# An attention and feed-forward block on eight cores: where the warm-up products get their ones, and which queue issues the first loads

## The chip, the cores and the metric

The program runs on all 8 cores of one Trainium2 chip. Each core does the same work on its own two of the sixteen sequences, and no core waits for another. The metric is the device time of the slowest core in microseconds.

## The reference

The block is attention followed by a feed-forward layer, each with a residual and a layer norm behind it, on an input of 16 sequences of 512 tokens with 256 columns. The attention is the linear form: an exponential of q and k after the largest of each head's 16 columns is taken off, and then products without a softmax.

```python
q, k, v = proj(Wq, bq), proj(Wk, bk), proj(Wv, bv)        # x @ W.T + b, 16 heads of 16 columns
q_kern, k_kern = _kernel_exp(q), _kernel_exp(k)           # exp(x - max over the head's columns)
kv = einsum('bhsd,bhse->bhde', k_kern, v)
denom = einsum('bhqd,bhd->bhq', q_kern, sum(k_kern, axis=2)) + 1e-06
y = einsum('bhqd,bhde->bhqe', q_kern, kv) / denom[..., None]
x = _layernorm(x + y @ Wo.T + bo)
h = relu(einsum('bsd,fd->bsf', x, quantize(W1)) + b1)      # weights rounded to -1, 0, 1
x = _layernorm(x + einsum('bsf,df->bsd', h, quantize(W2)) + b2)
```

All inputs are float32.

## The kernel before, in words

Each core holds its whole share in SBUF and there is no loop over tiles of memory: every operand is loaded once, and each engine has its instructions written out in a fixed order, with semaphores between the engines. A sequence (batch b, 0 or 1) is four token tiles j of 128 rows; the 256 input columns are two halves c of 128, since a product sums over 128 partitions at a time.

**The loads.** SyncE issues all thirteen of them one after the other from one list (L212 and on), on one queue. The first two bring the first half c = 0: `lead` is 128 rows of 768 numbers (Wq and Wk for c = 0, and the columns of token tiles 0 and 1 of the first sequence, 384 KB), and `x_rest` is 128 rows of 256 numbers (token tiles 2 and 3 of it, 128 KB). Then come `lead_second` (all of c = 1, 512 KB), `bqk` (the two biases on every partition, 256 KB), `x_second` (the second sequence, 512 KB), and after it the later weights and the residual input. Each load has a semaphore of its own; the first product of a tile waits for it.

**TensorE (PE).** It waits until GpSimd has written a 128 x 128 tile `ones` (`const_set`), and runs 8 products of that tile with itself into a PSUM bank that nobody reads (the warm-up, L375; a float32 product shows as two passes in the trace, so 16 passes). Then it computes q and k of the first sequence: c = 0 for tiles j = 0, 1, 2, 3 and then c = 1 for them, each 128 x 512, so 16 passes. It waits for `s_lead[0]` ahead of the first, for `s_x_rest` ahead of j = 2, and for `s_lead[1]` ahead of c = 1. A tile is whole only after its c = 1 product. The second sequence follows behind `s_xt_second`, tile by tile.

**The stage behind it.** VectorE (DVE) waits for the biases once (`s_w["bqk"]`), then for each of the eight tiles adds them (`qk_add`, L541) and takes the largest of each head (`qk_top`, L546). GpSimd (POOL) takes it off (`qk_less_top`, L716), ScalarE (ACT) takes the exponential (`exp_tile`, L426), and GpSimd sums k over the tiles (`k_over_tiles`, L726). The sum of all tiles is what the next products wait for. The rest (the products with the weights, the normalisations, the quantised feed-forward layers) isn't touched.

**The constants.** Before the engines start on their lists, the program's preamble already writes a column of ones, `const-float32-1.0`, 128 x 1, as one of four such constants (L857), and then all engines pass a barrier. GpSimd's own list begins with `ones`, two halves of `rounder`, two pieces of `stats` and `minus_half`; each raises `const_set` by one.

Of the kernel before, what the change touches and what calls it, by code (L numbers as in the profile page):

```python
# [7 lines left out]
F32 = mybir.dt.float32  # L8
# [5 lines left out]
P = 128  # L14
# [6 lines left out]
WARM_UP = 8  # L21


def attention_ffn_block(nc, x, lead, x_rest, lead_second, bqk, x_second, w1_t, w2_t, wvo_t, consts, bo_b2, out):
# [10 lines left out]
    with ExitStack() as ctx:  # L35
        def sb(name, shape, dt=F32):
            return ctx.enter_context(nc.sbuf_tensor(name, shape, dt))
# [4 lines left out]
        def sem(name):  # L42
            return ctx.enter_context(nc.semaphore(name))
# [3 lines left out]
        CUT = 2 * D + S // 2  # L47
        lead_sb = sb("lead_sb", [P, ND, 2 * D + S])
        bqk_rows = sb("bqk_rows", [P, 2 * D])
# [15 lines left out]
        ones = sb("ones", [P, P])  # L65
# [38 lines left out]
        ps = ctx.enter_context(nc.psum_tensor("ps", [P, 8, 512], F32))  # L104

        WARM = 6
# [12 lines left out]
        s_lead = [sem(f"s_lead{c}") for c in range(ND)]  # L119
        s_w = {n: sem(f"s_{n}") for n in ("bqk", "w1_0", "w1_1", "w2_0", "w2_1", "wvo", "consts", "bo_b2")}  # L120
        s_x = [sem(f"s_x{b}") for b in range(NB)]
        s_x_rest = sem("s_x_rest")
# [84 lines left out]
        @block.sync  # L207
        def _(sp):
            def load(dst, src, signal):
                sp.dma_start(dst, src).then_inc(signal, 16)  # L210

            load(lead_sb[:, 0, 0:CUT], lead, s_lead[0])  # L212
            load(lead_sb[:, 0, CUT:], x_rest, s_x_rest)
            load(lead_sb[:, 1, :], lead_second, s_lead[1])
            load(bqk_rows[:, :], bqk, s_w["bqk"])
            load(xt_second[:, :, :], x_second, s_xt_second)
            load(w1[:, 0, :], w1_t[:, 0, :], s_w["w1_0"])
            load(w1[:, 1, :], w1_t[:, 1, :], s_w["w1_1"])
            load(xs[0][:, :, :], x[0].rearrange("(p j) c -> p j c", j=NJ), s_x[0])
            load(const_cols[:, :], consts, s_w["consts"])  # L220
            load(xs[1][:, :, :], x[1].rearrange("(p j) c -> p j c", j=NJ), s_x[1])
            load(wvo[:, :, :, :], wvo_t, s_w["wvo"])
            for half in range(2):
                rows = slice(half * NF // 2, (half + 1) * NF // 2)
                load(w2[:, rows, :], w2_t[:, rows, :], s_w[f"w2_{half}"])
            load(bo_b2_rows[:, :, :], bo_b2, s_w["bo_b2"])

            sp.wait_ge(res_ready, NJ)
            sp.dma_start(out[0].rearrange("(p j) c -> p j c", j=NJ), xs[0][:, :, :]).then_inc(s_out, 16)
            for j in range(NJ):  # L230
                if j < NJ - 1:
                    sp.wait_ge(res_ready, NJ + j + 1)
                else:
                    sp.wait_ge(last_ready, 1)
                sp.dma_start(out[1].rearrange("(p j) c -> p j c", j=NJ)[:, j, :], xs[1][:, j, :]).then_inc(s_out, 16)
            sp.wait_ge(s_out, 16 * (1 + NJ))

        @block.tensor
        def _(pe):
            def mm(dst, lhs, rhs, start, stop):  # L240
                return nc.tensor.matmul(dst, lhs, rhs, start=start, stop=stop)  # L241
# [6 lines left out]
            def qk_part(b, j, c):  # L248
                part = mm(ps[:, QK[b][j], :], x_cols(b, j, c), lead_sb[:, c, 0:2 * D], c == 0, c == ND - 1)
                if c == ND - 1:  # L250
                    part.then_inc(qk_done, 1)
# [106 lines left out]
            def ffn2(b, j):  # L358
# [11 lines left out]
                                  f == 0 and part is h_hi, f == NF - 1 and part is h_lo)  # L370
                last.then_inc(f2_done, 1)

            pe.wait_ge(const_set, 1)
            for _ in range(WARM_UP):
                mm(ps[:, WARM, 0:P], ones[:, :], ones[:, :], True, True)  # L375

            for c in range(ND):
                pe.wait_ge(s_lead[c], 16)
                for j in range(NJ):
                    if c == 0 and j == NJ // 2:  # L380
                        pe.wait_ge(s_x_rest, 16)
                    qk_part(0, j, c)
# [39 lines left out]
        def _(act):  # L422

            def exp_tile(b, j):
                act.wait_ge(qk_shift, NJ * b + j + 1)
                nc.scalar.activation(qk_exp[b][:, j, :], qk_pre[:, j, :], ACT.Exp).then_inc(exp_done, 1)  # L426
# [64 lines left out]
            def normalise2(b, j):  # L491
# [2 lines left out]
                nc.scalar.activation(xs[b][:, j, :], xs[b][:, j, :], ACT.Identity, scale=rstd2[b][:, j:j + 1],  # L494
                                     bias=shift2[b][:, j:j + 1]).then_inc(res_ready, 1)

            for j in range(NJ):
                exp_tile(0, j)
            exp_tile(1, 0)
# [363 lines left out]
```

## Time and profile before

| | |
|---|---|
| median of 3 runs | 79.78 us (79.73 to 89.68) |
| the profiled execution's own time | 79.69 us |
| its span on the slowest core (core 3) | 77.9 us |
| spans of the eight cores | 77.0 to 77.9 us |
| PE busy, share of the span | 72.0 us, 92% |
| DVE, ACT, POOL busy | 54.5, 41.0, 40.5 us |
| HBM read, written by a core | 5.85 MB, 1.05 MB |

The span goes from the first to the last instruction of a core; the 1.8 us that the time has on top of it lie around the program. PE's busy time counts a pass that runs at half the pace as busy too, so that a full row of PE in the first microseconds doesn't tell whether it gets on. The chain of waits, read with the first microseconds of several cores, does.

### The profile page before, as it was taken

What the parts mean: (1) busy time and instruction counts of PE and PEld (TensorE: products, weight loads), DVE (VectorE), ACT (ScalarE), POOL (GpSimd) and SP (SyncE); (2) the same over time, 40 slices, a digit from 0 to 9 for tenths busy, and PEclk for the clock granted to TensorE, in tenths of its full rate; (3) what the DMA queues carried; (4) which work ended last, traced back from release to release, by engine and by line L of the source; (5) the groups of instructions that cost most, each with busy time, mean ns of one, the idle gap of its engine ahead of it and who ended that gap; (6) DMA issues with size and microseconds to landing.
All of it is one profiled execution on the core that took longest, in us unless ns stands there. A gap on an engine that the chain in (4) does not pass through costs nothing.

```text
span 77.9 us, 1106 instructions; the slowest of 8 cores (77.0 to 77.9 us)
## 1 busy us (share of the span) xinstructions
PE 72.0 (92%) x376; PEld 57.3 (74%) x376; DVE 54.5 (70%) x115; ACT 41.0 (53%) x62; POOL 40.5 (52%) x58
## 2 busy tenths in 40 slices
PE   4999999999999999999999999999999999999600
PEld 4963444443787699989698888888889999999500
DVE  0000069999889979999889999998778096666540
ACT  6000002344499999996929598999274004433320
POOL 3000007899999905214453197560099998544420
PEclk9999999999999999999999999999999999999999
DMA  0799999999930079690000000000009991017211
GB/s 2 251 287 266 366 269 279 300 307 217 311 147 0 0 111 158 104 171 3 4 0 0 0 0 0 8 4 0 0 10 171 166 172 23 8 61 272 71 67 67
DMA packets 4854, 9.07 MB, mean 116 GB/s; under 512 B 368, under 2 KB 3184, under 8 KB 4848
## 3 DMA queue, kind: packets, MB, share of 16 engines
q1 hardware_dynamic: 2736, 6.90, 29.0%
q0 software_dynamic: 2112, 2.10, 18.7%
q8 instruction: 3, 0.05, 0.3%
q14 instruction: 3, 0.02, 0.1%
HBM read 5.85 MB, written 1.05 MB: 89 GB/s over the span
## 4 chain that ended last, share of the span: by engine, by line
PE 69%; POOL 11%; issue 7%; DVE 7%; ACT 2%; POOLq 1%; DVEq 0%
PE ps L241 65%; POOL k_tok L726 6%; POOL qk_pre L716 4%; DVE qk_max L546 3%; DVE qk_pre L541 2%; PE ps L321 2%; PE ps L291 2%; ACT q_t L466 1%; POOLq L35 1%; POOL rstd L772 1%; DVE stats L657 1%; DVE xs L655 1%; DVE xs L665 1%; ACT m L461 0%; POOL shift L777 0%
## 5 line engine op out<-in xcount | busy, mean ns | idle before, releaser
L716 POOL TENSOR_TENSOR qk_pre<-qk_pre,qk_max 128x512 f32<-128x512 f32 x8 | 9.4, 1182 | 11.3 <-DVE qk_max L546 11.3
L241 PE MATMUL ps<-w2q,h_hi 128*128 128x256 f32 x64 | 14.6, 276 | 0.0
L241 PE MATMUL ps<-w2q,h_lo 128*128 128x256 f32 x64 | 14.6, 276 | 0.0
L426 ACT ACTIVATE qk_exp<-qk_pre 128x512 f32<-128x512 f32 x8 | 5.1, 632 | 15.9 <-POOL qk_pre L716 15.7
L541 DVE TENSOR_TENSOR qk_pre<-ps,bqk_rows 128x512 f32<-128x512 f32 x8 | 5.5, 683 | 10.5 <-PE ps L241 10.4
L749 POOL TENSOR_TENSOR h_lo<-qk_pre,h_hi 128x512 fp32r<-128x512 f32 x8 | 11.2, 1811 | 1.9 <-ACT qk_pre L489 1.9
L241 PEld LDWEIGHTS ps<-w2q,h_hi 128*128 128x128 f32 x64 | 12.0, 188 | 0.0
L241 PEld LDWEIGHTS ps<-w2q,h_lo 128*128 128x128 f32 x64 | 12.0, 188 | 0.0
L494 ACT ACTIVATE xs<-xs,shift,rstd 128x256 f32<-128x256 f32 x7 | 4.2, 604 | 11.0 <-POOL shift L777 11.0
L241 PE MATMUL ps<-x_hi,w1q 128*128 128x512 f32 x32 | 9.9, 400 | 0.0
L241 PE MATMUL ps<-x_lo,w1q 128*128 128x512 f32 x32 | 9.6, 391 | 0.0
L241 PE MATMUL ps<-lead_sb 128*128 128x512 f32 x16 | 8.3, 678 | 0.0
L241 PE MATMUL ps<-m,q_t 128*128 128x256 f32 x32 | 7.5, 382 | 0.1
L241 PE MATMUL ps<-qk_exp,xs 128*128 128x256 f32 x32 | 7.4, 382 | 0.0
L486 ACT ACTIVATE h_hi<-ps,const_cols 128x512 fp32r<-128x512 f32 x8 | 5.5, 691 | 3.2 <-PE ps L241 3.1
L772 POOL TENSOR_TENSOR rstd<-mv,minus_half 128x1 f32<-128x1 f32 x8 | 5.0, 621 | 4.3 <-DVE mv L659 4.3
L655 DVE TENSOR_TENSOR xs<-ps,xs 128x256 f32<-128x256 f32 x8 | 3.4, 420 | 5.4 <-PE ps L241 3.5
L241 PE MATMUL ps<-lead_sb,xt_second 128*128 128x512 f32 x16 | 7.0, 592 | 0.0
L241 PEld LDWEIGHTS ps<-x_lo,w1q 128*128 128x128 f32 x32 | 6.0, 188 | 1.3
L641 DVE TENSOR_SCALAR h_hi<-ps,b_neg 128x512 fp32r<-128x512 f32 x8 | 5.9, 743 | 1.4 <-PE ps L241 1.4
L241 PEld LDWEIGHTS ps<-m,q_t 128*128 128x128 f32 x32 | 5.8, 190 | 1.2 <-ACT m L461 0.5
L241 PEld LDWEIGHTS ps<-qk_exp,xs 128*128 128x128 f32 x32 | 5.9, 190 | 1.1 <-ACT qk_exp L426 0.3
(76 smaller groups left out, 131.6 us busy)
## 6 DMA issues: line engine op xcount, KB each, us to landing
w<-w_t SPq DMA_DIRECT2D x4, 512.0 KB, 12.5
xs<-bo_b_rows POOLq DMA_DIRECT2D x4, 512.0 KB, 5.7
xs<-x SPq DMA_DIRECT2D x2, 512.0 KB, 11.9
lead_sb<-lead_second SPq DMA_DIRECT2D x1, 512.0 KB, 5.8
xt_second<-x_second SPq DMA_DIRECT2D x1, 512.0 KB, 7.2
wvo<-wvo_t SPq DMA_DIRECT2D x1, 512.0 KB, 13.1
out<-xs SPq DMA_DIRECT2D x1, 512.0 KB, 2.7
out<-xs SPq DMA_DIRECT2D x4, 128.0 KB, 1.8
```

What stands on the lines that cost most here:

```text
L241: return nc.tensor.matmul(dst, lhs, rhs, start=start, stop=stop)
L426: nc.scalar.activation(qk_exp[b][:, j, :], qk_pre[:, j, :], ACT.Exp).then_inc(exp_done, 1)
L486: nc.scalar.activation(h_hi[b][:, f, :], bank, ACT.Relu, bias=bias)
L494: nc.scalar.activation(xs[b][:, j, :], xs[b][:, j, :], ACT.Identity, scale=rstd2[b][:, j:j + 1], bias=shift2[b][:, j:j + 1]).then_inc(res_ ...
L541: nc.vector.tensor_tensor(qk_pre[:, j, :], ps[:, QK[b][j], :], bqk_rows[:, :], ALU.add).then_inc(qk_added, 1)
L546: nc.vector.tensor_reduce(qk_max[:, j, :], heads(qk_pre[:, j, :]), AX_X, ALU.max).then_inc(qk_maxed, 1)
L641: nc.vector.tensor_scalar(h_hi[b][:, f, :], bank, low, None, ALU.max).then_inc(hhi_kept, 1)
L655: nc.vector.tensor_tensor(xs[b][:, j, :], ps[:, F2[j], 0:D], xs[b][:, j, :], ALU.add).then_inc(r2_done, 1)
L716: nc.gpsimd.tensor_tensor(heads(qk_pre[:, j, :]), heads(qk_pre[:, j, :]), qk_max[:, j, :].unsqueeze(2).to_broadcast([P, 2 * HEADS, HD]), A ...
L726: nc.gpsimd.tensor_tensor(k_tok[b][:, :], before, qk_exp[b][:, j, D:2 * D], ALU.add).then_inc(k_tok_ready, 1)
L749: nc.gpsimd.tensor_tensor(h_lo[b][:, f, :], h_full[:, i % NH, :], h_hi[b][:, f, :].bitcast(F32), ALU.subtract).then_inc(hlo_ready[0], 1)
L772: nc.gpsimd.tensor_tensor(rstd2[b][:, j:j + 1], mv2[b][:, j, 1:2], minus_half[:, 0:1], ALU.pow).then_inc(rstd2_done, 1)
```

## The change

The 8 warm-up products no longer read the tile `ones`, but the preamble's column of ones, read 128 times over through a stride of zero, for both operands; they come ahead of the wait for `const_set`. `lead` is loaded in two halves of 64 partitions, one issued by SyncE and one by ScalarE, that raise the same semaphore, and PE waits for 32 on it. `x_rest` and `bqk` move from SyncE's list to ScalarE's, behind the second half of `lead`. Nothing else is changed.

```diff
-            load(lead_sb[:, 0, 0:CUT], lead, s_lead[0])
-            load(lead_sb[:, 0, CUT:], x_rest, s_x_rest)
+            load(lead_sb[0:P // 2, 0, 0:CUT], lead[0:P // 2, :], s_lead[0])
             load(lead_sb[:, 1, :], lead_second, s_lead[1])
-            load(bqk_rows[:, :], bqk, s_w["bqk"])
             load(xt_second[:, :, :], x_second, s_xt_second)
...
+            full = nc.const_aps.tensor(1.0, [P, P], F32)
+            for _ in range(WARM_UP):
+                mm(ps[:, WARM, 0:P], full, full, True, True)
+
             pe.wait_ge(const_set, 1)
-            for _ in range(WARM_UP):
-                mm(ps[:, WARM, 0:P], ones[:, :], ones[:, :], True, True)
 
             for c in range(ND):
-                pe.wait_ge(s_lead[c], 16)
+                pe.wait_ge(s_lead[c], (32, 16)[c])
...
+            act.dma_start(lead_sb[P // 2:P, 0, 0:CUT], lead[P // 2:P, :]).then_inc(s_lead[0], 16)
+            act.dma_start(lead_sb[:, 0, CUT:], x_rest).then_inc(s_x_rest, 16)
+            act.dma_start(bqk_rows[:, :], bqk).then_inc(s_w["bqk"], 16)
             for j in range(NJ):
                 exp_tile(0, j)
```

SyncE's list from its start, as a difference (`-` before, `+` after); a row is one load, with partitions x numbers:

```order
 L207 UNCONDITIONAL_BRANCH
-L210 DMA lead_sb<-lead 128x768
-L210 DMA lead_sb<-x_rest 128x256
+L210 DMA lead_sb<-lead 64x768
 L210 DMA lead_sb<-lead_second 128x1024
-L210 DMA bqk_rows<-bqk 128x512
 L210 DMA xt_second<-x_second 128x1024
 L210 DMA w<-w_t 128x1024 x2
```

`lead_second` was third on SyncE's queue, behind all of c = 0, and is now second, behind half of `lead`; `x_second` was fifth and is third.

ScalarE's list from its start, in the same form:

```order
 L421 UNCONDITIONAL_BRANCH
+L497 DMA lead_sb<-lead 64x768
+L498 DMA lead_sb<-x_rest 128x256
+L499 DMA bqk_rows<-bqk 128x512
 L426 ACT_TABLE_LOAD
 L426 ACTIVATE qk_exp<-qk_pre 128x512 x6
```

ScalarE had nothing ahead of the load of its table and its first exponential; now it issues three loads ahead of both.

TensorE's list from its start, before, with the semaphores waited for:

```order
L238 UNCONDITIONAL_BRANCH [waits barrier_Pool_Activation_PE_DVE_SP_release]
L241 MATMUL ps<-ones 128x128 [waits const_set]
L241 MATMUL ps<-ones 128x128 x7
L241 MATMUL ps<-lead_sb 128x512 [waits s_lead0]
L241 MATMUL ps<-lead_sb 128x512
L241 MATMUL ps<-lead_sb 128x512 [waits s_x_rest]
L241 MATMUL ps<-lead_sb 128x512
L241 MATMUL ps<-lead_sb 128x512 [waits s_lead1]
```

and after:

```order
L236 UNCONDITIONAL_BRANCH [waits barrier_Pool_Activation_PE_DVE_SP_release]
L239 MATMUL ps<-const-float32-1.0 128x128 x8
L239 MATMUL ps<-lead_sb 128x512 [waits s_lead0,const_set]
L239 MATMUL ps<-lead_sb 128x512
L239 MATMUL ps<-lead_sb 128x512 [waits s_x_rest]
L239 MATMUL ps<-lead_sb 128x512
L239 MATMUL ps<-lead_sb 128x512 [waits s_lead1]
```

The warm-up waits for the barrier alone, the wait for `const_set` moved to the first real product, and the order of the products is the same.

## Rows read from the trace of the kernel before

**Rows 1.** Spans of the cores: us from first to last instruction, mean granted clock.
```profile
core 0: 77.0 us, clock 0.991
core 2: 77.7 us, clock 0.989
core 3: 77.9 us, clock 1.000
```
**Rows 2.** Chain of waits of core 3, in order of time: start us, us, what.
```profile
0.98 9.34 PE ps L241 x26
...
10.42 0.70 DVE qk_pre L541
...
15.60 0.69 POOL k_tok L726
...
48.66 22.88 PE ps L241 x160
```
**Rows 3.** Timeline of core 0: VectorE's first add (start us, us, engine, line, operation).
```profile
9.41 0.69 DVE L541 TENSOR_TENSOR qk_pre<-ps,bqk_rows 128x512 f32<-128x512 f32 x1 [9.41 <-PE ps L241]
```
**Rows 4.** Timeline of core 2: VectorE's first add.
```profile
10.07 0.69 DVE L541 TENSOR_TENSOR qk_pre<-ps,bqk_rows 128x512 f32<-128x512 f32 x1 [10.07 <-PE ps L241]
```
**Rows 5.** Timeline of core 3, its start, and the first exponential.
```profile
0.28 0.10 POOL L857 MEMSET const-float32-1.0<- 128x1 f32 x1
...
0.72 1.28 ACT L426 ACT_TABLE_LOAD   x1 [0.72 <-PEq L857]
...
0.73 0.38 SPq L210 DMA_DIRECT2D lead_sb<-lead  x1
...
0.98 3.78 PE L241 MATMUL ps<-ones 128*128 128x128 f32 x16 [0.98 <-POOL rounder L782]
...
1.16 0.42 SPq L210 DMA_DIRECT2D lead_sb<-x_rest  x1
1.64 0.42 SPq L210 DMA_DIRECT2D lead_sb<-lead_second  x1
2.10 0.43 SPq L210 DMA_DIRECT2D bqk_rows<-bqk  x1
2.57 0.43 SPq L210 DMA_DIRECT2D xt_second<-x_second  x1
...
13.07 0.63 ACT L426 ACTIVATE qk_exp<-qk_pre 128x512 f32<-128x512 f32 x1 [11.06 <-POOL qk_pre L716]
```
**Rows 6.** Timeline of core 3, weight loads of the first products with `lead_sb`.
```profile
5.56 0.33 PEld L241 LDWEIGHTS ps<-lead_sb 128*128 128x128 f32 x1 [0.52 <-issue]
...
6.42 0.33 PEld L241 LDWEIGHTS ps<-lead_sb 128*128 128x128 f32 x1 [0.52 <-issue]
...
7.14 0.19 PEld L241 LDWEIGHTS ps<-lead_sb 128*128 128x128 f32 x1 [0.39 <-issue]
...
7.57 0.19 PEld L241 LDWEIGHTS ps<-lead_sb 128*128 128x128 f32 x1 [0.24 <-issue]
```
**Rows 7.** Timeline of core 2, the same stretch.
```profile
4.90 0.19 PEld L241 LDWEIGHTS ps<-lead_sb 128*128 128x128 f32 x1 [0.24 <-issue]
...
8.83 3.70 PE L241 MATMUL ps<-lead_sb 128*128 128x512 f32 x8 [0.77 <-DMA lead_sb<-lead_second]
```
**Rows 8.** DMA issues of core 3: size, us from issue to landing.
```profile
lead_sb<-lead_second SPq DMA_DIRECT2D x1, 512.0 KB, 5.8
...
lead_sb<-lead SPq DMA_DIRECT2D x1, 384.0 KB, 3.8
...
lead_sb<-x_rest SPq DMA_DIRECT2D x1, 128.0 KB, 3.9
```
**Rows 9.** DMA issues of core 2.
```profile
lead_sb<-lead_second SPq DMA_DIRECT2D x1, 512.0 KB, 7.1
...
lead_sb<-x_rest SPq DMA_DIRECT2D x1, 128.0 KB, 3.1
```
**Rows 10.** DMA issues of core 0.
```profile
xt_second<-x_second SPq DMA_DIRECT2D x1, 512.0 KB, 8.4
```
**Rows 11.** Core 2 by stretch: length, busy PE, PEld, DVE, ACT, POOL; PEclk, DMA share, GB/s.
```profile
2.00:3.00 1.00, 1.00 (x6) 1.00 (x6) 0.00 (x0) 0.01 (x1) 0.00 (x0) 1.00 0.85 323
3.00:4.00 1.00, 1.00 (x7) 1.00 (x6) 0.00 (x0) 0.00 (x0) 0.00 (x0) 1.00 0.57 182
...
6.00:7.00 1.00, 1.00 (x3) 0.38 (x2) 0.00 (x0) 0.00 (x0) 0.00 (x0) 1.00 0.88 234
```
**Rows 12.** Timeline of core 3, a load that GpSimd issues later.
```profile
25.91 1.46 POOL L734 DMA_DIRECT2D xs<-bo_b_rows  x1
```

## The prediction

> **What bounds the kernel now.** I read the cores first, then the chain of waits of the slowest, then the first ten microseconds of a few cores, since the change touches nothing behind them. The cores end between 77.0 and 77.9 us, though all do the same work [rows 1]. The chain of core 3 says where they can differ: PE until VectorE's first add at 10.42, then VectorE and GpSimd until the sum of k over the tiles, then PE nearly to the end [rows 2]. So everything behind hangs on when VectorE makes its first add. Set beside the spans this holds closely: core 0 adds first at 9.41 and ends at 77.0 (67.6 later), core 2 at 10.07 and 77.7 (67.6), core 3 at 10.42 and 77.9 (67.5) [rows 1 to 4]. My sum is therefore: time = 79.69 (the profiled execution's own, 0.09 under the median of the runs) + how much later the latest core's first add comes than 10.42.
>
> Two different things set that add. On **core 3** it is PE's pace. The granted clock is written as 1.00 all through, but the same 128x512 passes start 0.86 apart up to 6.42 and 0.43 apart from 7.14 on [rows 6]: they run at the lower of the two levels, 1.2 GHz, and then at 2.4 GHz, with the turn near 7.0. The engine had been busy since 0.98 by then [rows 5]. On core 2 the passes are 0.43 apart from the start [rows 7], so its turn came before 4.9. There the add is set by **a landing**: PE has done its eight c = 0 passes, sits idle 0.77, and goes on at 8.83, when `lead_second` has come (issued 1.64, 7.1 on its way, 8.7) [rows 5, 7, 9]. From 8.83 to the add at 10.07 are 1.24.
>
> **The warm-up.** It starts at 0.98, released by GpSimd, while ScalarE and SyncE are off at 0.72 and 0.73 [rows 5]. Its operand is now written at 0.28, ahead of the barrier, so it starts at about 0.73: 0.25 earlier, and its 16 passes of 3.78 end at 4.51 and not at 4.76. Does that move the add? Only on a core like core 3, and half at most by each of two ways. A pass that starts earlier while the pace is low gains half of what it starts earlier, 0.12. If the turn comes 0.25 earlier too, that is another 0.12; it may as well stay where it is. So 0.12 to 0.25 on such a core, and nothing on one like core 2. Whether a read through a stride of zero has another price isn't seen anywhere in this trace; the nearest row is the warm-up itself, 3.78, and an excess would be hidden up to the landing of `lead` (0.73 + 3.8 = 4.53) [rows 5, 8]. I take none. The wait for `const_set`, moved to the first product, was met at 0.98: nothing.
> The Trainium skill (TensorE: Matmul & The Clock Gate, What's actually happening) says that the turn doesn't count matmuls and varies with where the first of them falls against a clock of the chip's own that no kernel resets. By that rule a start 0.25 earlier brings the turn forward on a few cores and leaves it on the others. The turns before 4.9 on core 2 and near 7.0 on core 3, behind the same start, agree.
>
> **The first load in halves.** SyncE issued all 128 rows in 0.38 and they landed 3.8 after the issue began [rows 5, 8]. Issuing was 0.38 of that, and is still at the front of each half's way. ScalarE passes the barrier at 0.72, so its half starts as soon as SyncE's, if its issue costs what SyncE's does, 0.38 to 0.43. No row has an issue by ScalarE; from above it is bounded by the slowest that the trace has, 1.46 by GpSimd [rows 12], which would put the second half 1.1 later; from below by an issue half as long, a gain of 0.2. I take SyncE's price, as both take the same kind of instruction: the landing of `lead` is unchanged. The three issues keep ScalarE 1.3 (4.4 by GpSimd's price) ahead of its table load of 1.28; its first exponential comes at 13.07 after 11.06 of idle time, so this costs nothing either way [rows 5].
> The Trainium skill (DMA: Bandwidth & Descriptors, Rules for kernel authors) advises against two transfers to disjoint halves of the partitions, since both spread over the same 16 engines and only take turns. By that rule the halves bring nothing, and the sum is left as it is.
>
> **What moves past what.** This is the term that I think decides. Before, one queue brought 384 KB `lead`, 128 KB `x_rest`, 512 KB `lead_second`, 256 KB `bqk`, in that order. Now SyncE's queue is half of `lead`, `lead_second`, `x_second`, and ScalarE's is half of `lead`, `x_rest`, `bqk`. If the 16 DMA engines take a row of each queue in turn, the halves of `lead` finish together, and then 128 rows of `x_rest` alternate with 128 rows of `lead_second`: `x_rest`, which landed at 1.16 + 3.1 = 4.3 on core 2, is complete only when 1,024 KB have moved, about when `lead_second` is, at 8.7 [rows 5, 9]. And PE needs it ahead of j = 2: it does four passes and stands idle, where before it stood idle after eight. From the wait's end to the add it then has 4 x 0.43 = 1.72 more to do than it had, 1.24 + 1.72 = 2.96. With a start at 8.83 the add of core 2 would be at 11.79. From that I take off two things. The last row of `x_rest` has its turn one row of `lead_second` earlier: 4 KB at a sixteenth of 234 GB/s [rows 11] is 0.28. And two queues may fill gaps that one leaves: the DMA share between 2 and 4 us is 0.85 and 0.57 [rows 11], so up to 0.58 of those two; I take 0.4. The add comes at 11.79 - 0.28 - 0.4 = 11.11, which is 0.69 past 10.42. `bqk` by the same turns alternates with `x_second` and comes no later than that does: on core 0 that was 2.57 + 8.4 = 10.97 [rows 5, 10], just under the same 11.1, so it adds nothing to the sum but would hold the add there if `x_rest` were early. What was hidden and no longer is: the landing of `x_rest` had 4 passes (1.7 to 3.4) of cover ahead, and `bqk` had all 8 rows of `x_second` behind it.
>
> **The sum.** The latest core's add moves from 10.42 to about 11.1; the gain of the earlier start lies on cores that now wait for a landing anyway. 79.69 + 0.69 = 80.38; I forecast **80.3 us**, a little under it because the landings differ from core to core (core 3 has `lead_second` at 1.64 + 5.8 = 7.4 [rows 5, 8]) and one as late as core 2's need not come in each run. Without the two deductions it is 79.69 + 1.37 = 81.06.
>
> **The rivals.**
> - **The order of landing stays, and the earlier start is left over** (faster, but within 2%). If an engine takes all of a load's rows before it looks at the other queue, and ScalarE's loads come up first, `x_rest` still precedes `lead_second`. Then core 3 gains 0.12 to 0.25, and 0.1 more if the halves land earlier, until core 2's 10.07 is the latest: 79.34 to 79.57, middle 79.45. For it: both engines are off within 0.01 of each other [rows 5]. Against it: SyncE has nothing else to do, and with its loads up first the same habit puts the whole of `lead_second` ahead of `x_rest`, which is the forecast again.
> - **Turns by bytes.** `x_rest` then lands after 640 KB, not late, but `lead_second` has the 256 KB of `bqk` ahead of it: 256 KB at 234 to 323 GB/s [rows 11] are 0.8 to 1.1, core 2's add goes to 10.9 to 11.2, and the time to 80.2 to 80.4. Another mechanism with the forecast's number; I count it with it.
> - **The pace turns later** (slower by over 2%). A core whose pace hasn't doubled when PE runs dry behind its fourth c = 0 pass might turn only later. The turns of core 2 and core 3 are at least 7.0 - 4.9 = 2.1 apart behind one start [rows 6, 7], so I put it at 2 to 3 later; at half the pace that costs half, 1.0 to 1.5, on top of 11.1: 81.4 to 81.9. It decides when PE's idle time starts before the turn. Against it: on a core that is still slow, four passes of 0.86 from 4.5 last until 7.9, and by then all turned.
> - **The change doesn't do what it says**: the warm-up starts no earlier, for instance since PE itself leaves the barrier late. 79.6 to 79.8 with the order kept, and the forecast unchanged without it.
>
> **How the numbers follow.** The late landing, by either kind of turn, 0.55; the order kept, 0.30; something between, where both effects nearly cancel (79.6 to 80.0), 0.09; the late turn 0.05; more than 2% faster 0.01, as nothing in the rows could give 1.6 us. Two per cent, 1.6 us, is about what a measurement of this kernel tells from no change. The likeliest case has 79.9 to 81.1 by itself. The range goes from 79.3 (order kept, all gains) to 81.1 (no deduction) and leaves out the late turn and the ends of the others. Within 2% is nearly all of it: 0.93; faster 0.01; slower 0.06.
>
> **What would show it.** In the profile of the changed kernel: the warm-up's first pass at 0.7 (right) or 0.98 (wrong). On some cores a wait of PE for DMA `x_rest` after four passes, ending between 7 and 8.7 (right), or none, with the wait for `lead_second` still the only one (the order kept). A first add of VectorE released by DMA `bqk` would say that the biases were the later one. ScalarE's issues at 0.4 each from 0.72; at 1 or more, `lead` is what is late. The latest first add plus 67.5 must give the span: if it doesn't, a stage behind was touched and the whole reading is wrong.

## The result and the profile after

The change makes the kernel slower: 82.98 us median of 6 runs (82.02 to 91.57) against 79.92 of 6 runs of the kernel before, a ratio of 1.033 with a 95% interval of 1.0303 to 1.0357, which is 2.6 us. I had forecast 80.3 within 79.3 to 81.1. The profiled execution took 83.86 us and is one that the comparison leaves out, since one core alone (core 4) was far behind; the runs it keeps lie at 82.02 to 82.48, with slowest spans of 80.2 to 80.7. So core 4 is read below as the worst case, and the other seven cores as the common one.

The spans of the cores, us from first to last instruction and mean granted clock, answer to [rows 1]:

```profile
core 0: 79.3 us, clock 0.996
core 1: 79.6 us, clock 0.991
...
core 4: 82.1 us, clock 0.979
```

The chain of waits of core 4, start us, us, what, answers to [rows 2]:

```profile
0.74 0.57 ACTq L497
...
1.34 8.46 DMA lead_sb<-x_rest
...
9.84 4.55 PE ps L239 x6
...
14.50 0.70 DVE qk_pre L544
```

The chain no longer begins with PE but with a transfer: PE stands and waits for `x_rest` until 9.84. From the first add at 14.50 to the end of the span are 67.6, as before (67.5 to 67.6 there), so nothing behind the add has changed and the whole loss lies ahead of it. The timeline of core 4 there (start us, us, engine, line, operation), beside [rows 5]:

```profile
0.73 0.55 SPq L210 DMA_DIRECT2D lead_sb<-lead  x1
...
0.74 0.57 ACTq L497 DMA_DIRECT2D lead_sb<-lead  x1
0.77 3.51 PE L239 MATMUL ps<-const-float32-1.0 128*128 128x128 f32 x16 [0.77 <-PEq L860]
...
1.34 0.83 ACTq L498 DMA_DIRECT2D lead_sb<-x_rest  x1
...
2.20 0.45 ACTq L499 DMA_DIRECT2D bqk_rows<-bqk  x1
...
4.88 1.96 PE L239 MATMUL ps<-lead_sb 128*128 128x512 f32 x4 [0.60 <-DMA lead_sb<-lead]
...
9.84 6.68 PE L239 MATMUL ps<-lead_sb 128*128 128x512 f32 x11 [3.01 <-DMA lead_sb<-x_rest]
...
10.89 0.33 PEld L239 LDWEIGHTS ps<-lead_sb 128*128 128x128 f32 x1 [0.33 <-issue]
11.75 0.33 PEld L239 LDWEIGHTS ps<-lead_sb 128*128 128x128 f32 x1 [0.52 <-issue]
```

Four things stand in it. The warm-up starts at 0.77 and no longer at 0.98. The issues of the two halves take 0.55 and 0.57, where SyncE issued the whole load in 0.38. PE is idle 0.60 ahead of `lead` and 3.01 ahead of `x_rest`. And behind that second wait the passes, 0.43 apart before it, are 0.86 apart from 10.89 on. The same core by stretch (length, busy time of PE, PEld, DVE, ACT, POOL, then the granted clock, DMA share, GB/s) shows the fall:

```profile
10.00:10.70 0.70, 0.70 (x2) 0.33 (x3) 0.00 (x0) 0.00 (x0) 0.00 (x0) 1.00 0.93 342
...
11.00:12.00 1.00, 1.00 (x3) 0.48 (x2) 0.00 (x0) 0.00 (x0) 0.00 (x0) 0.50 0.84 258
12.00:14.10 2.10, 2.10 (x3) 0.75 (x3) 0.00 (x0) 0.00 (x0) 0.00 (x0) 0.50 0.94 276
14.10:15.00 0.90, 0.90 (x3) 0.38 (x2) 0.50 (x1) 0.00 (x0) 0.00 (x0) 0.98 1.01 322
```

The clock is granted at 1.00 (2.4 GHz) up to 10.7, at 0.50 (1.2 GHz) from 11.0 to 14.1, and then at 0.98. The engine had been idle from 6.8 to 9.8.

On **core 1** it is another place. PE waited 0.52 for `lead`, hardly at all for `x_rest`, and yet adds first at 12.15. Its weight loads:

```profile
6.88 0.33 PEld L239 LDWEIGHTS ps<-lead_sb 128*128 128x128 f32 x1 [0.52 <-issue]
7.87 0.29 PEld L239 LDWEIGHTS ps<-lead_sb 128*128 128x128 f32 x1 [0.65 <-DMA lead_sb<-x_rest]
8.59 0.33 PEld L239 LDWEIGHTS ps<-lead_sb 128*128 128x128 f32 x1 [0.43 <-issue]
9.44 0.33 PEld L239 LDWEIGHTS ps<-lead_sb 128*128 128x128 f32 x1 [0.52 <-issue]
10.15 0.19 PEld L239 LDWEIGHTS ps<-lead_sb 128*128 128x128 f32 x1 [0.38 <-issue]
```

They stay about 0.86 apart until 9.44: the turn to the full pace came near 10, 3 us later than the latest of the kernel before [rows 6]. The profile writes the granted clock of this stretch as 1.00 all the same, as it did for the slow passes of core 3 before; a late turn is read here, and in all that follows, from the spacing of the passes alone. Core 6 did the same. And on cores 2, 3, 5 and 7 VectorE had its products and waited for the biases. On core 2:

```profile
11.97 0.69 DVE L544 TENSOR_TENSOR qk_pre<-ps,bqk_rows 128x512 f32<-128x512 f32 x1 [11.97 <-DMA bqk_rows<-bqk]
```

Before, the same row said PE [rows 4]. The DMA issues of core 2 (size, us from issue to landing), beside [rows 9]:

```profile
lead_sb<-lead_second SPq DMA_DIRECT2D x1, 512.0 KB, 5.9
...
bqk_rows<-bqk ACTq DMA_DIRECT2D x1, 256.0 KB, 9.8
...
lead_sb<-lead SPq DMA_DIRECT2D x1, 192.0 KB, 3.0
...
lead_sb<-lead ACTq DMA_DIRECT2D x1, 192.0 KB, 4.2
...
lead_sb<-x_rest ACTq DMA_DIRECT2D x1, 128.0 KB, 7.3
```

ScalarE's half of `lead` comes 1.2 after SyncE's, `lead_second` now lands ahead of `x_rest`, and `bqk` is last. How the two queues share the engines is in the queue rows of core 4 by the microsecond (q1 is SyncE's, q10 ScalarE's: packets, MB, share of 16 engines). From 2 to 3:

```profile
q1 hardware_dynamic: 74, 0.19, 60.2%
q10 hardware_dynamic: 25, 0.08, 35.2%
```

from 4 to 5, when `x_rest`, issued by 2.17, is next on ScalarE's queue:

```profile
q1 hardware_dynamic: 64, 0.25, 142.4%
q10 hardware_dynamic: 1, 0.00, 0.3%
```

and from 6 to 7:

```profile
q1 hardware_dynamic: 53, 0.18, 61.5%
q10 hardware_dynamic: 93, 0.09, 38.5%
```

From 4 to 5 it is one packet against 64, and SyncE's queue gets all; from 6 to 7 both move, ScalarE's with half of the bytes of the other. So `x_rest` starts late and then shares. Neither of the prediction's orders, rows in turn or whole loads in turn, fits this cleanly. Nor do two queues move more: from 2 to 9 us this core got 1.78 MB, in the kernel before 1.84.

So there are three candidates for the loss: `lead` late with an idle PE whose pace turns late or falls, `x_rest` late, `bqk` late. The experiments ran on four chips (1 to 4, 5 to 8, 9 to 12 and 13 to 15 on one each), on which the kernel before has medians of 81.3 to 81.5 us; each is compared with it there. Microseconds in an expectation are on the first chip's scale of 79.9, so they are held against the ratio.

### The profile page after: what moved, and what is told of

It is laid out like the page before. It is cut to its first block, busy times and chain, and to the rows that moved or that the text cites. A ratio compares the mean times of both kernels' runs of the same rounds, so it can differ in the third digit from the quotient of the medians.

```text
span 82.1 us, 1108 instructions; the slowest of 8 cores (78.6 to 82.1 us)
## 1 busy us (share of the span) xinstructions
PE 72.8 (89%) x376; PEld 57.2 (70%) x376; DVE 54.5 (66%) x115; ACT 40.9 (50%) x62; POOL 40.5 (49%) x58
## 4 chain that ended last, share of the span: by engine, by line
PE 59%; DMA 10%; POOL 10%; issue 7%; DVE 7%; ACT 2%; POOLq 1%; ACTq 1%; DVEq 0%
PE ps L239 56%; DMA lead_sb<-x_rest 10%; POOL k_tok L729 5%; POOL qk_pre L719 4%; DVE qk_max L549 3%; DVE qk_pre L544 2%; PE ps L319 2%; PE ps L289 2%; ACT q_t L466 1%; POOLq L35 1%; ACTq L497 1%; POOL rstd L775 1%; DVE stats L660 1%; DVE xs L658 1%; DVE xs L668 1%
## 5 line engine op out<-in xcount | busy, mean ns | idle before, releaser
L239 PE MATMUL ps<-lead_sb 128*128 128x512 f32 x16 | 9.1, 720 | 3.6 <-DMA lead_sb<-x_rest 3.0
L752 POOL TENSOR_TENSOR h_lo<-qk_pre,h_hi 128x512 fp32r<-128x512 f32 x8 | 11.2, 1815 | 1.9 <-ACT qk_pre L489 1.9
L239 PEld LDWEIGHTS ps<-lead_sb 128*128 128x128 f32 x16 | 3.4, 225 | 8.6 <-issue 4.8
```

Of the source, the lines that this page charges most:

```text
L752: nc.gpsimd.tensor_tensor(h_lo[b][:, f, :], h_full[:, i % NH, :], h_hi[b][:, f, :].bitcast(F32), ALU.subtract).then_inc(hlo_ready[0], 1)
```

## The experiments

**1. The warm-up alone** (`warm_only`). The change's warm-up, the loads of before.

```diff
+            full = nc.const_aps.tensor(1.0, [P, P], F32)
+            for _ in range(WARM_UP):
+                mm(ps[:, WARM, 0:P], full, full, True, True)
+
             pe.wait_ge(const_set, 1)
-            for _ in range(WARM_UP):
-                mm(ps[:, WARM, 0:P], ones[:, :], ones[:, :], True, True)
```

> The warm-up alone as in the change (column of ones through a stride of zero, ahead of the wait); all loads as before. Theory 1 (the loss is x_rest landing behind lead_second, and what TensorE's pace does after the idle time): nothing of the loss is here; the warm-up starts at 0.77 instead of 0.98 and ends 0.2 earlier, and the time is 79.6 to 79.9, ratio 0.997 to 1.001. Theory 2 (an earlier end of the warm-up leaves the engine idle for longer ahead of lead, 0.6 to 1.5 us in the changed kernel, and the pace turns later for it): the loss or a part of it is here, 80.5 or more, and some core has its passes 0.86 apart beyond 8 us.

Measured: ratio 0.9987 (0.9962 to 1.0011). The 0.21 us earlier start is real and worth nothing that can be measured, and it costs nothing either while `lead` is whole and early.

**2. The loads alone** (`loads_only`): the change with the warm-up of before put back.

> The loads alone as in the change (halves of lead, x_rest and bqk on ScalarE's queue); the warm-up as before. Theory 1: the whole loss, 82.0 to 82.9, ratio 1.025 to 1.04, with x_rest landing 6.5 to 8.5 after its issue and a wait of TensorE for it after four passes on nearly every core. Theory 2: less than half of the loss, 80.0 to 81.0.

Measured: 1.0208 (1.0159 to 1.0258), below theory 1's band, which the interval only touches, and more than theory 2 allows: most of the loss, not all. Cores 1 and 6 had their turn at 9.4 and 9.6 behind 0.58 and 0.75 of idle time ahead of `lead`, and `bqk` released the first add on the six others. On the slowest core of this execution, core 2, it was `bqk` alone, and no late turn:

```profile
13.77 0.69 DVE L542 TENSOR_TENSOR qk_pre<-ps,bqk_rows 128x512 f32<-128x512 f32 x1 [13.77 <-DMA bqk_rows<-bqk]
```

**3. `x_rest` back on SyncE's queue** (`x_rest_on_sp`).

```diff
             load(lead_sb[0:P // 2, 0, 0:CUT], lead[0:P // 2, :], s_lead[0])
+            load(lead_sb[:, 0, CUT:], x_rest, s_x_rest)
             load(lead_sb[:, 1, :], lead_second, s_lead[1])
...
-            act.dma_start(lead_sb[:, 0, CUT:], x_rest).then_inc(s_x_rest, 16)
```

> The changed kernel with x_rest back on SyncE's queue, directly behind SyncE's half of lead and ahead of lead_second; the other half of lead and bqk stay on ScalarE's. Theory 1: x_rest lands by 5.5 us, no core waits for it, and most of the loss is gone: 79.8 to 80.6; what is left is the later landing of lead's second half (4.7 to 5.9 in the changed kernel against 4.0 to 4.9 before). If it is the halves that cost (theory 3), the loss stays above 1.5 us: 81.4 or more.

Measured: 1.0186 (1.0116 to 1.0255): my theory 1 fell. `x_rest` landed at 5.1 to 6.2 and no core waited for it, and yet 1.5 us of the change's 2.6 stayed. The trace shows what is left, on core 7:

```profile
0.77 3.75 PE L240 MATMUL ps<-const-float32-1.0 128*128 128x128 f32 x16 [0.77 <-PEq L860]
6.04 8.18 PE L240 MATMUL ps<-lead_sb 128*128 128x512 f32 x14 [1.52 <-DMA lead_sb<-lead]
...
9.58 0.34 PEld L240 LDWEIGHTS ps<-lead_sb 128*128 128x128 f32 x1 [0.52 <-issue]
10.20 0.19 PEld L240 LDWEIGHTS ps<-lead_sb 128*128 128x128 f32 x1 [0.28 <-issue]
```

PE was idle 1.52 ahead of `lead` and stayed at the lower pace until about 10. Cores 1 and 3 did the same behind 0.82 and 1.02, with first adds at 11.96 to 12.62; the other five, turned by 6.5, added at 9.96 to 10.36, two of them behind 0.87 and 0.88 of idle time. One late core of eight is enough to set the time.

**4. Fillers in the wait for `x_rest`** (`fill_the_wait`): 8 more warm-up products between tile 1 and tile 2.

> The changed kernel with 8 more warm-up products between tile 1 and tile 2 of the first half, where TensorE stood idle 0.3 to 3.0 us for x_rest; nothing else. It tells apart the two parts of the loss. If the fall or the late turn of TensorE's pace is a part of it (core 4 of the changed kernel ran at half the pace from 10.7 to 14.1 us behind 3.0 us of idle time, cores 1 and 6 turned near 10), the passes behind the wait are 0.43 apart on every core and the time falls by 0.5 to 1.0, to 81.0 to 82.0. If the wait for the landing is all of it, the time stays at 82.5 or gets longer by what the fillers hold up (a core at the lower pace takes 3.5 us for them): 82.4 to 83.5.

Measured: 1.0424 (1.0343 to 1.0504), which is 83.3 on the first chip's scale, in the second band: slower, by what the fillers hold up. It does not show that the pace has no part, since a core that hadn't waited long, or was at the lower pace, would pay for all 8 fillers; no usable trace shows which it was. The profiled execution took 422 us, with PE far below its pace throughout; no other execution did, nothing here explains it, and I read nothing from that trace.

**5. Idle time ahead of `lead`, and nothing else** (`short_warm_up`): the kernel before with `WARM_UP = 5`.

> The kernel before with 5 warm-up products instead of 8; all loads as before. It adds nothing but idle time of TensorE ahead of lead: the warm-up ends near 3.3 and lead lands at 4.0 to 4.9, 0.7 to 1.6 us later, as the changed kernel has it (0.2 to 1.5). Pace theory (idle time ahead of the first product can put the turn to the full pace off to 9 to 10.5 us, on one to three cores of eight, as in the three kernels with halves): the slowest core gets 1.0 to 2.0 later, ratio 1.010 to 1.025. If only the landings cost, the ratio is 1.000 within 0.003.

Measured: 1.0206 (1.0169 to 1.0243), as the pace theory had it and as much as the change's loads cost. No load is touched; the products that are left out are the idle time. On core 4 (`lead` at 4.1):

```profile
0.98 2.50 PE L241 MATMUL ps<-ones 128*128 128x128 f32 x10 [0.98 <-POOL rounder L782]
4.20 10.12 PE L241 MATMUL ps<-lead_sb 128*128 128x512 f32 x16 [0.71 <-DMA lead_sb<-lead]
...
9.48 0.34 PEld L241 LDWEIGHTS ps<-lead_sb 128*128 128x128 f32 x1 [0.52 <-issue]
10.30 0.19 PEld L241 LDWEIGHTS ps<-lead_sb 128*128 128x128 f32 x1 [0.48 <-issue]
```

Seven of the eight cores turned at 8.3 to 10.8, each behind 0.54 to 1.25 of idle time; the one with 0.36 turned at 6.3.

**6. The idle time filled** (`long_warm_up`): `x_rest_on_sp` with `WARM_UP = 11`.

> The kernel with halves of lead on two queues and x_rest on SyncE's (x_rest_on_sp), with 11 warm-up products instead of 8: they end near 5.9 at the lower pace, so that TensorE isn't idle ahead of lead (5.2 to 5.9 there). Pace theory: no core turns later than 7.2, first adds at 10 to 11.2, and 0.5 to 1.5 of the 1.5 that x_rest_on_sp lost come back: ratio 1.003 to 1.012. If the turn isn't tied to the idle time, some cores still turn at 9 to 10.5 and the ratio stays at 1.018 or more.

Measured: 1.0066 (1.0039 to 1.0093), from 1.0186. No core turned after 6.6. Core 7 again:

```profile
0.77 5.04 PE L240 MATMUL ps<-const-float32-1.0 128*128 128x128 f32 x22 [0.77 <-PEq L860]
5.74 7.35 PE L240 MATMUL ps<-lead_sb 128*128 128x512 f32 x16
```

It does more work than experiment 3, and this core ends 2.0 us sooner (span 79.9 against 81.9); by the ratios, each against the kernel before on its own chip, it is 1.0.

**7. Both halves on SyncE's queue** (`halves_on_sp`): the kernel before with `lead` in two loads, one behind the other.

> The kernel before with lead in two halves of 64 partitions, both issued by SyncE, the rest of the order as before. If it is the second queue that makes lead late (its half waits its turn behind SyncE's, and lead_second's rows run beside it), lead lands at 4.2 to 5.0, 0.1 to 0.4 later for one more issue of 0.4, and the ratio is 1.000 to 1.008. If halves are late by themselves, lead lands at 4.9 to 5.9 again, some cores turn late, and the ratio is 1.015 or more.

Measured: 1.0064 (1.003 to 1.0097), from the three of seven runs that had no core far behind. The other four took 83.17 to 83.73 with one core at 81.4 to 81.9, in the profiled one a late turn near 10 behind 0.69 of idle time. A late turn is what this case is about; so 1.0064 is the lower edge, and the median of all seven, 83.17 against 81.34, is 1.022. `lead` is as late as with two queues: all eight cores waited for it, and PE began its products at 4.86 to 5.93, where the kernel before had begun by 4.94. So halves are late by themselves, as the expectation's second case had it. The issues say a part of it. On core 7, both halves by SyncE:

```profile
0.73 1.16 SPq L210 DMA_DIRECT2D lead_sb<-lead  x2
```

A half costs 0.55 or more to issue even when no other engine issues anything, against 0.38 for the whole.

**8. `lead` whole, `x_rest` and `bqk` on ScalarE's queue** (`lead_whole`).

> The changed kernel with lead whole on SyncE's queue again, x_rest and bqk on ScalarE's, lead_second right behind lead on SyncE's. If an engine takes whole loads in turn, x_rest (first on its queue now) runs beside or ahead of lead, lands by 5.5, and lead is later by at most the 128 KB, 4.3 to 5.2; bqk runs ahead of lead_second, which comes at 7.5 to 9.0. The ratio is 1.000 to 1.012, the upper part where a core turns late. If SyncE's loads always go first, x_rest lands at 7 to 8.5 again and the ratio is 1.010 to 1.02, without late turns.

Measured: 1.0264 (1.0223 to 1.0305), above both bands. `x_rest` and `bqk` came early (4.4 to 6.6, 8.3 to 9.4), but `lead` at 4.1 to 6.1. Core 4, with `lead` at 4.1, added at 8.97, the earliest of any kernel here; core 5, with 1.91 of idle time, fell back to half the clock:

```profile
7.50:10.90 3.40, 3.40 (x5) 1.33 (x4) 0.00 (x0) 0.00 (x0) 0.00 (x0) 0.51 0.99 240
```

and added at 12.64. Its issues, whole loads by two engines at once:

```profile
0.73 0.38 SPq L210 DMA_DIRECT2D lead_sb<-lead  x1
0.73 0.41 ACTq L497 DMA_DIRECT2D lead_sb<-x_rest  x1
```

So it is not the issuing side by side that made 0.38 into 0.55, but the half.

**9. The same with `WARM_UP = 11`** (`lead_whole_long`).

> lead_whole with 11 warm-up products instead of 8. There the cores without a late turn added first at 9.0 to 10.2, which is earlier than before, and two turned or fell late behind 0.6 and 1.9 us of idle time. With the idle time filled (lead at 4.1 to 6.1) the late turns go and the slowest first add is 10.2 to 10.9: ratio 0.998 to 1.006. If the longer warm-up costs a core with an early lead as much as it saves (its products end at 5.9 at the lower pace, lead at 4.4), the ratio is 1.005 to 1.01. Without a cure it stays at 1.02 or more.

Measured: 1.0098 (1.0068 to 1.0128). This is the second of the three cases: no late turn, but `lead` at 6.4 on the slowest core, and its add at 11.18.

**10. The whole change with `WARM_UP = 11`** (`change_long_warm_up`).

> The changed kernel with 11 warm-up products instead of 8 (to about 5.9 at the lower pace); nothing else. It leaves the late landings of x_rest (7.3 to 9.8 in the changed kernel) and of bqk (10.9 to 12.0), and takes the idle time ahead of lead away. If the late landings alone were the loss, the ratio stays at 1.025 to 1.033. If the turn is the other part, no core turns at 9 to 10.5 for want of work ahead of lead, first adds lie at 11 to 12 with bqk or x_rest behind them, and the ratio is 1.008 to 1.018. A core may still fall behind a long wait for x_rest; that would show as a stretch at half the granted clock after 7 us.

Measured: 1.0128 (1.0092 to 1.0164). No core turned late or fell; first adds at 10.98 to 12.86, five of eight released by `bqk` (11.2 to 12.0), and the latest on the core whose `x_rest` came at 9.8. That is about the price of the late `x_rest` and `bqk`, with the pace cured: 1.0 us.

**11. One more warm-up product, the loads of before** (`warm_only_9`).

> The warm-up through the stride of zero, as in warm_only, with 9 products instead of 8, all loads as before. They end at 5.0 at the lower pace, against 4.76 before and 4.55 in warm_only, and lead lands at 3.7 to 4.9. Idle time ahead of lead is gone on every core; but a core whose pace turns late now starts lead 0.25 later than before. Between the two: ratio 0.997 to 1.003. More than 1.004 would say that a warm-up that is 0.25 too long costs as much as it saves.

Measured: 0.9983 (0.9963 to 1.0002): the lowest of all, and not told apart from the kernel before.

**12. `bqk` alone on ScalarE's queue**, `WARM_UP = 10` (`bqk_on_act`).

> The warm-up through the stride of zero with 10 products, lead and x_rest as before on SyncE's queue, bqk alone on ScalarE's. Second load of the other queue beside lead: bqk's rows take turns with lead's, so lead lands 0.3 to 1.0 later (4.4 to 5.5), as in lead_whole with x_rest; lead_second lands as before or up to 0.5 earlier. Ratio 1.000 to 1.008. If bqk waits behind lead, lead lands as before and the ratio is 0.997 to 1.002.

Measured: 1.0345 (1.0296 to 1.0394), far above both cases of the expectation and the worst by load order alone. `lead` is whole, first on its queue and issued in 0.38, and comes late. Core 3:

```profile
lead_sb<-lead SPq DMA_DIRECT2D x1, 384.0 KB, 5.9
bqk_rows<-bqk ACTq DMA_DIRECT2D x1, 256.0 KB, 6.2
...
6.75 4.51 PE L240 MATMUL ps<-lead_sb 128*128 128x512 f32 x6 [2.08 <-DMA lead_sb<-lead]
```

A load nobody needs before 9 lands with the one that everybody waits for. `lead` came at 4.8 to 7.0; three other cores added at 11.6 to 11.8 behind it, at the full pace, so here a part of the loss is the plain delay.

**13 to 15. The change, its loads, and its halves, side by side.** `halves_two_queues` is the change with `x_rest` and `bqk` back on SyncE's queue in the old order.

> The changed kernel itself, beside the two others on one chip. It measured 1.033 on the first chip, and its loads alone (loads_only) 1.021 on the second. If the earlier end of the warm-up (4.55 instead of 4.76) adds to the idle time ahead of lead and with that to the late turns, it is slower here than loads_only_again by 0.3 to 1.0 us: 1.025 to 1.035 against 1.018 to 1.025. If the difference is the chip's, the two agree within 0.003.

> loads_only once more, beside change_again: 1.018 to 1.026 by both theories.

> The changed kernel with x_rest and bqk both back on SyncE's queue in the old order; only the second half of lead stays on ScalarE's. x_rest lands by 5.6 and bqk by 9.5, so what is left is the late landing of lead (4.6 to 5.9) and the late turns behind it. Theory: first adds of 9.8 to 10.7 where the pace turned by 7, 11.5 to 13 where it didn't, and a ratio of 1.008 to 1.02, most of it from one or two late cores. If the halves on two queues were innocent, lead lands by 4.9 and the ratio is under 1.003.

Measured: the change 1.0297 (1.0194 to 1.04), its loads alone 1.0209 (1.0121 to 1.0297), the halves on two queues 1.0249 (1.02 to 1.0298). The last is above its band and is the finding: halves of `lead` are enough for a loss as large as that of all the moved loads. The three intervals overlap, so what `x_rest` and `bqk` add to it isn't told from these three. The landings on core 0:

```profile
lead_sb<-lead SPq DMA_DIRECT2D x1, 192.0 KB, 3.7
lead_sb<-lead ACTq DMA_DIRECT2D x1, 192.0 KB, 4.3
lead_sb<-x_rest SPq DMA_DIRECT2D x1, 128.0 KB, 4.2
```

`lead` is whole at 0.73 + 4.3 = 5.0, PE idle 0.69, the turn at 9.5, the first add at 11.96. Two other cores were as late. Whether the earlier end of the warm-up adds to it (1.030 against 1.021) stays open: the intervals overlap.

## Why the prediction was wrong, step by step

- **What bounds the kernel** (the latest first add plus 67.5): right. 14.50 + 67.6 = 82.1 on core 4, and within 0.1 of 67.5 on six of the other seven (68.2 on core 5). In the profiled executions on the other chips it is 67.4 to 69.9.
- **The warm-up**: start at 0.77, forecast 0.73; the gain of 0.12 to 0.25 couldn't be measured (0.9987). The stride of zero has no price: 3.75 for the 16 passes against 3.78.
- **The first load in halves** is the step that failed. I priced it at nothing, on SyncE's 0.38 per issue. A half took 0.55 to issue, and, more than that, one half landed up to 1.5 after the other, so that `lead` was whole at 4.5 to 5.8 where it had been at 4.0 to 4.9. With both halves on SyncE's queue it was as late (experiment 7), so the second queue isn't the reason; why halves land late stays open beyond their issues. Even then I would have priced the delay as a delay. What it costs is the idle time: over 0.5 us without work ahead of `lead`, and a core may stay at the lower pace until 8.3 to 10.8. I had written that the turn could come earlier or stay; it comes later. Experiment 5 shows that price without any load moved, experiment 6 the way back, and `halves_two_queues` that halves alone lose about 2.0 us of the 2.4 that the change loses beside it.
  Idle time is not all of it. Over the 16 profiled executions that can be read, the kernel before and the change included, 22 of 128 cores kept the lower pace until 8.3 to 10.8, and each had been idle 0.52 to 1.52 ahead of `lead`; but 34 cores that had been idle 0.52 to 1.91 there were at the full pace by 7.7, many of them since their warm-up. No core that was idle for less, and didn't run dry again before its turn, turned that late.
  The page TensorE: Matmul & The Clock Gate of the Trainium skill (What's actually happening) says the turn depends on where the first matmul falls against a clock that no kernel resets. By it turns scatter from core to core, and they do: behind 0.6 to 0.9 of idle time some cores turned near 4 and others near 10. The page puts the scatter at half a microsecond either way; here it is several, and the measurement decides.
- **The Trainium skill's rule on halves** (DMA: Bandwidth & Descriptors, Rules for kernel authors: two transfers to disjoint halves of the partitions only take turns, don't bother). I took it to mean no gain and no loss. The traces agree with no gain; the loss is measured here, 1.0249.
- **What moves past what**: right in kind. `x_rest` lands behind `lead_second`, at 7.8 to 9.8 where I took 8.0, and PE waits behind its fourth pass on five cores (0.30 to 3.01). The order by rows in turn was wrong, and the order by whole loads (SyncE's first), which I had put as the forecast again, only in part right: the queues share from 5 on. The size was short: `x_rest` landed up to 9.8, beyond my undiscounted 8.7, since I took its bound from one core's landing of one run. The first deduction rested on the order by rows, the second on a gap that two queues don't fill (1.78 MB against 1.84). In place of my 0.69 the late landings cost about 1.0 (experiment 10).
- **`bqk` adds nothing**: wrong. It landed at 10.9 to 12.0, not by 10.97, and released the first add on four cores.
- **The rivals**: the one slower by over 2% got 0.05. It named the right kind of loss (a core at the lower pace for 2 to 3 us longer) at the wrong wait, and its 81.4 to 81.9 is short of the 82.0 to 82.5 measured. On core 4 the lower pace did come behind the wait for `x_rest`, but as a fall and not as a late turn: I had argued for cores that are still slow, without asking about cores that are already fast. "Turns by bytes" ends at 80.5 by its own numbers, not 80.4, which changes nothing.
- **The range** ended at 81.1, the sum of one mechanism. It held no price for a late `lead` at all, though I had the bound of 1.1 in hand.

## What to carry to other kernels

A warm-up is only as good as the work that follows it at once. Before moving the first load, compare its landing with the end of the warm-up on every core; half a microsecond of idle time between them can cost two on the slowest core, and more than one core of eight will show it. A second queue added no bandwidth in the first microseconds, and `bqk` alone on it made the first load later than 4.9 on seven of eight cores, `x_rest` and `bqk` on three, though nobody needed them yet. Splitting the first load made it late too, on one queue as on two. So put what is needed first alone at the head of one queue, and size the warm-up to its latest landing.

## What the runs showed of the hardware

- A clock already granted in full fell back to half behind idle times of 3.01 us in the changed kernel, 1.91 in `lead_whole` and 2.08 in `bqk_on_act`. Behind 2.31 in `change_long_warm_up` it didn't, so not always.
- A load of 64 partitions took longer to issue than one of 128 with twice the bytes: 0.54 to 0.57 against 0.37 to 0.38, on SyncE alone as beside ScalarE. The load issued right behind it took 0.55 to 0.58 instead of 0.42 on SyncE, and 0.71 to 0.84 on ScalarE.
- Two queues whose loads are issued together weren't served evenly. With equal halves of `lead`, ScalarE's landed 0.8 to 1.5 after SyncE's on seven of eight cores of the changed kernel (on core 6 it was the other way, 3.8 against 5.0).
- The chips differ. On the four of the experiments the granted clock averaged 0.76 to 0.88 from 15 to 27 us on cores 0, 2, 4 and 6, and 1.00 from 40 to 60; on the first chip it was 1.00 in both stretches, in both kernels. The kernel before takes 1.4 to 1.6 us longer on the four; that this clock is the reason is likely, and not shown. From `warm_only`, core 0:

```profile
15.00:27.00 12.00, 12.00 (x36) 7.75 (x35) 10.35 (x17) 7.48 (x11) 11.28 (x13) 0.81 0.61 181
```
